# A two-layer block on one core: ScalarE's spread of the compact scores and its norm of the summed output one level sooner, the last key-norm selector one level later

## The chip, the cores and the metric

The kernel runs on one core of one Trainium2 chip. The metric is the device time of one execution in microseconds (us). TensorE (PE, with its weight loads as PEld), VectorE (DVE), ScalarE (ACT), GpSimd (POOL) and SyncE (SP) each run their own instructions in program order and wait for one another by semaphores.

## What is computed

The input has 8 sequences of 1024 tokens with 128 features. The first layer is a gated linear attention with 8 heads of 64, the second a mixture of 8 experts with two chosen per token and a shared expert. Both are added to the input through a layer norm:

```python
def attention(x, ...):                       # layer norm inside, gamma and beta drawn
    q, k, v = xn @ Wq, xn @ Wk, xn @ Wv      # 8 heads of 64
    alpha = sigmoid(xn @ Wa + ba)
    k = k / max(norm(k), 1e-12)
    S_t = alpha_t[:, None] * S_{t-1} + k_t[:, None] * v_t[None, :]
    o_t = q_t @ S_t                          # scan over the 1024 tokens
    return concat(o) @ Wo + x

x = x + layernorm(attention(layernorm(x)))
x = x + layernorm(experts(layernorm(x)) + shared(layernorm(x)))
```

## The kernel before

The tokens are cut into 16 groups of 512 (NG = 16, four tiles of 128). The attention stage goes through the groups in order; the experts follow as a second stage, which the change doesn't touch. The heads are taken in four pairs; a half c of a group holds two of them (pairs 2c and 2c+1). A half runs through seven levels l = 0 to 6, which double the reach of the scan from 1 to 64 tokens. So a step is (g, c, l), and a group has 14 of them, (0,0) to (0,6) and (1,0) to (1,6).

In each step TensorE makes the scores of a level for both pairs (`level`, into one of two PSUM banks), and VectorE multiplies queries and keys by the gates (`update`, line 917). Up to level 4 VectorE also merges the scores into a compact tile AC (`merge`). ScalarE brings the scores into the full tile AT: `spread` (line 799, two instructions) copies AC into it, and `place` (line 790) adds levels 5 and 6. TensorE's `level` of the next half's step 0 waits for `place` of level 5 (`pl(g, c - 1, l + BLOCKS)`), since it writes the same bank. `within_tiles` waits for `place` of level 6.

Beside the levels every engine works through items that the table `BESIDE` hands out by step. An item is (kind, how many groups later, number): "k", "q" and "a" are projections of the next or the same group into one of two banks PJ, which ScalarE evacuates (`take`, lines 757, 763, 769); "v" is a value projection, which VectorE scales by the key norms (`scale_values`, line 957); "s" is the selector that sums the squares of the keys (eight small matmuls, line 635), which VectorE reads with `key_squares`; "r" and "kv" feed the running state; "f" adds what the states give, "o" is the output projection, "x", "l" and "t" serve the norms and the router. Below, q0, q1, a0 to a3 are the projections of the next group in the steps (1,2) to (1,6), and V0, v0 to v3 the scalings and projections of the values of the group itself. A projection waits until the item two places before it has left its bank (`bank_free`). So v1 waits for V0 and a1 for the evacuation of q1.

ScalarE's order is written out by the loop over the steps: in a step of level 6 first `spread` and `place` of level 5, then the items of the step, then `place` of level 6. At (1,4) it applies the norm of the summed output of the group before (`apply(PLAIN[ATTENDED], ...)`, line 429 on OSUM), whose statistics VectorE makes at (1,2) and whose roots GpSimd makes after them (`roots`, lines 421 to 424).

GpSimd's order within a group is: `key_norms(g, 0)`, the roots of the coming and of the fed norm, `gate_products(g, 1)`, `key_norms(g, 1)` (line 873), two runs `one_run(g, 2)` and `one_run(g, 3)` (line 854), the remainder of the input (line 440), the roots of the attended norm, then a wait for the norm of OSUM and the sum into X (line 898), then `first_half(g + 1)`: `one_run(g + 1, 0)`, `one_run(g + 1, 1)` and `gate_products(g + 1, 0)` (line 867). `one_run(g, p)` waits for the evacuations of q and of a of pair p. `scale_values(g, 0)`, that is V0, waits for `key_norms(g, 1)`.

Of the kernel before, what the change touches and what calls it, by code (L numbers as in the profile page):

```python
# [30 lines left out]
NG = B * SEQ // GT  # L31
# [15 lines left out]
BLOCKS = LEVELS.index(32)  # L47
# [179 lines left out]
def build(nc, x, Wq, Wk, Wv, Wa, ba, Wo, gamma, beta, gate_w, w_gate, w_up, w_down, sw_gate, sw_up, sw_down,  # L227
# [4 lines left out]
    with top:  # L232
# [70 lines left out]
        def add_residual(v, s, bank, slot, n):  # L303
            v.wait_ge(s.wo_done, n)
            nc.vector.tensor_tensor(OSUM[:, :, :], bank[:, :].rearrange("p (t d) -> p t d", d=D), X1[:, slot, :, :], ALU.add).then_inc(s.wo_read, 1)
            v.wait_ge(s.wo_read, n)

        def by_tile(w, i):
            return w[:, i, 0:EF].rearrange("p (t u) -> p t u", u=P)

        def by_unit(w, i):
            return w[:, i, 0:EF].rearrange("p (u t) -> p t u", t=FT)
# [59 lines left out]
        with att:  # L372
# [53 lines left out]
            def apply(row, src, dst):  # L426

                for t in range(NT):
                    last = nc.scalar.activation(dst(t), src(t), ACT.Identity, scale=RSA[:, row, t:t + 1], bias=NBA[:, row, t:t + 1])
                return last  # L430
# [46 lines left out]
            with nc.Block() as block:  # L477
                s = A[0]
# [57 lines left out]
                def _(v):  # L536
# [9 lines left out]
            BESIDE = {(0, 0): [("r", -1, 2), ("r", -1, 3), ("w", -1, 2)],  # L546
# [40 lines left out]
            with nc.Block() as block:  # L587
                s = A[1]
# [153 lines left out]
                def _(act):  # L742
# [39 lines left out]
                    def place(g, c, l):  # L782

                        sz = LEVELS[l]
                        act.wait_ge(s.lv_done, lv(g, c, l, 1))
                        if sz < CB:
                            act.wait_ge(s.spread, half(g, c) + 1)
                        for b in range(0, P, 2 * sz):
                            got = bank_of(g, c, l)[b:b + sz, :, 0:2 * NT * sz].rearrange("p h (n i) -> p h n i", i=sz)
                            last = nc.scalar.activation(AT[b:b + sz, :, :, :, b + sz:b + 2 * sz].rearrange("p h j t i -> p h (j t) i"), got, ACT.Copy)  # L790
                        last.then_inc(s.placed, 1)

                    def spread(g, c):

                        if half(g, c):
                            act.wait_ge(s.within_done, 2 * half(g, c))
                        act.wait_ge(s.merged, mg(g, c, BLOCKS - 1))
                        for b in range(0, P, CB):
                            last = nc.scalar.activation(AT[b:b + CB, :, :, :, b:b + CB].rearrange("p h j t i -> p (h j t) i"),
                                                        AC[b:b + CB, :, :, :, :].rearrange("p h j t i -> p (h j t) i"), ACT.Copy)  # L800
                        last.then_inc(s.spread, 1)

                    def fed_tiles(g):

                        act.wait_ge(s.x2_root, g + 1)
                        apply(PLAIN[FED], tile_of(g), lambda t: XH2[:, t, :]).then_inc(s.xh2_ready, 1)

                    for it in LEADING:
                        take(it)
                    for g, c, l in STEPS:  # L810
                        if l == NL - 1:
                            spread(g, c)
                            place(g, c, BLOCKS)
                        for it in plan[g, c, l]:
                            take(it)
                        if l == NL - 1:
                            place(g, c, l)
                        if (c, l) == (0, 2):
                            act.wait_ge(s.in_root, g + 1)
                            apply(PLAIN[COMING] if g == NG - 1 else TWICE, tile_of(g + 1), lambda t: XHAT[:, t, :]).then_inc(s.xhat_ready, 1)  # L820
                        elif (c, l) == (0, 3) and g >= 2:
                            fed_tiles(g - 2)
                        elif (c, l) == (1, 4) and g:
                            act.wait_ge(s.out_root, g)
                            apply(PLAIN[ATTENDED], lambda t: OSUM[:, t, :], lambda t: OSUM[:, t, :]).then_inc(s.normed, 1)
                        elif (c, l) == (1, 1) and g < NG - 1:
                            if g:
                                act.wait_ge(s.wo_read, g)
                            apply(PLAIN[COMING], tile_of(g + 1), lambda t: X1[:, (g + 1) % 2, t, :]).then_inc(s.x1_ready, 1)
                        if (g, c, l) == (NG - 2, 1, 0):  # L830
                            act.wait_ge(s.exp_in, 1)
                            nc.scalar.activation(LG[:, OPENING, :], LG[:, OPENING, :], ACT.Exp).then_inc(s.exp_done, 1)
                        if g == NG - 1 and c and l in (2, 3):
                            act.wait_ge(load_ffn, 8 * 16)
                            nc.scalar.activation(by_tile(GUH, l - 2), by_unit(GUR, l - 2), ACT.Copy)
                            nc.scalar.activation(GUH[:, l - 2, EF:], GUR[:, l - 2, EF:], ACT.Copy)
# [67 lines left out]
                def _(v):  # L904
                    link = Link(v, s.link)

                    def update(g, c, l, i):

                        p, sz = 2 * c + i, LEVELS[l]
                        v.wait_ge(s.lv_done, lv(g, c, l, i))  # L910
                        if l:
                            v.wait_ge(s.t_ready, 7 * half(g, c) + l)
                        else:
                            v.wait_ge(s.q_one, g * NP_ + p + 1)
                        z = halves(p, sz)
                        run = run_products(p, sz).unsqueeze(3).broadcast_to([P, 2, GT // sz // 2, sz])
                        nc.vector.tensor_tensor(z, z, run, ALU.mult).then_inc(s.up, 1)  # L917
# [65 lines left out]
                    for g, c, l in STEPS:  # L983
                        for i in range(2):
                            update(g, c, l, i)
                        if (c, l) == (1, 0) and g:
                            add_residual(v, s, OB[0], (g - 1) % 2, g)
                        if (c, l) == (1, 0):
                            scale_values(g, 3)
                        elif (c, l) == (0, 3):  # L990
                            key_squares(g, 2)
                        if l < BLOCKS:
                            merge(g, c, l)
                        if (c, l) == (0, 0) and g >= 2:
                            v.wait_ge(s.x_new, g - 1)
                            statistics(link, FED, tile_of(g - 2), s.x2_stat)
                        elif (c, l) == (0, 1) and g:
                            states(g - 1, 1)
                        elif (c, l) == (0, 3):
                            key_squares(g, 3)  # L1000
                        elif (c, l) == (0, 5):
                            scale_values(g, 0)
                        elif (c, l) == (0, 6):
                            scale_values(g, 1)
                            scale_values(g, 2)
                        elif (c, l) == (1, 1):
                            states(g, 0)
                        elif (c, l) == (1, 2) and g:
                            statistics(link, ATTENDED, lambda t: OSUM[:, t, :], s.out_stat)
                        elif (c, l) in ((1, 4), (1, 5)) and g < NG - 1:  # L1010
                            key_squares(g + 1, l - 4)
                        elif (c, l) == (1, 6) and g < NG - 1:
                            v.wait_ge(s.in_root, g + 1)
                            statistics(link, COMING, tile_of(g + 2), s.in_stat)
                        if (g, c, l) == (NG - 2, 0, 5):
                            centre(link, OPENING, s.exp_in)
                        elif (g, c, l) in OPENING_PARTS:
                            v.wait_ge(s.exp_done, 1)
                            v.wait_ge(load_ffn, 8 * 16)
                            route(link, OPENING_PARTS.index((g, c, l)), opening, s.routed)  # L1020
# [8 lines left out]
        with moe:  # L1029
# [83 lines left out]
            with nc.Block() as block:  # L1113
                s = M[0]
# [282 lines left out]
            with nc.Block() as block:  # L1397
                s = M[1]
# [69 lines left out]
```

## Time and profile before

| what | value |
|---|---|
| runs | 1446.25 us median of 3 (1439.25 to 1449.1) |
| profiled execution | 1438.9 us, its span 1437.1 us |
| granted TensorE clock, mean | 0.972 |
| busy: PE, PEld | 1299.8 us (90%), 1041.1 us (72%) |
| busy: DVE, ACT, POOL | 1011.5 (70%), 819.8 (57%), 859.9 us (60%) |
| the attention stage | from 43.5 us (first level) to about 865 us of the span |

The span is that of the profiled execution from its first to its last instruction; 1.8 us lie around it. The busy shares are means over two stages: only the attention stage holds the steps that change. In the timeline each row is an instruction or a merged run of equal ones, with its start, its length and, in brackets, the idle time of its engine before it and what ended that.

### The profile page before, as it was taken

Reading aid. Unit: us, or ns where it says so; the run is one execution under the profiler, and the core shown is the slowest. Engines: PE = TensorE matmul, PEld = TensorE weight load, DVE = VectorE, ACT = ScalarE, POOL = GpSimd, SP = SyncE. Lnnn points to the kernel's source line nnn. Section 1 sums busy time; section 2 is a strip of 40 time slices with the busy share of each in tenths; the row PEclk is TensorE's granted clock in tenths of the full one; section 3 lists DMA queues with packets and bytes.
Section 4 is the critical chain, followed back from the end, with each engine's and each line's share of the span. In section 5 each row is a group of like instructions: output and inputs, shape, how many; then the busy total and the mean of one; then the engine's idle time right before and its main releaser. Section 6 shows DMA issues by size and latency. Waiting matters only on the chain. (4 is left out here: it accounts for less than half of the span.)

```text
span 1437.1 us, 49286 instructions
## 1 busy us (share of the span) xinstructions
PE 1299.8 (90%) x20656; PEld 1041.1 (72%) x20656; DVE 1011.5 (70%) x2161; ACT 819.8 (57%) x1512; POOL 859.9 (60%) x934
## 2 busy tenths in 40 slices
PE   1899999999999999999999886789999999999997
PEld 0677877877787777787778775567777777777775
DVE  0687878778787877877878877766565666665564
ACT  2456565565556556556555663356666666665564
POOL 2654575476467457547646715466676667676665
PEclk9899999999999999999999988899999999999998
DMA  8000000000000000000000000000000000000000
GB/s 225 12 4 3 4 3 3 3 3 4 3 4 3 3 3 4 3 4 3 4 3 3 4 3 1 1 8 8 9 8 8 7 7 7 7 14 8 7 8 16
DMA packets 17687, 15.56 MB, mean 11 GB/s; under 512 B 2784, under 2 KB 14928, under 8 KB 17488
## 3 DMA queue, kind: packets, MB, share of 16 engines
q1 hardware_dynamic: 17488, 12.65, 3.1%
q8 instruction: 156, 2.56, 0.7%
q14 instruction: 43, 0.35, 0.1%
HBM read 8.45 MB, written 4.19 MB: 9 GB/s over the span
## 5 line engine op out<-in xcount | busy, mean ns | idle before, releaser
L1311 POOL TENSOR_TENSOR HGL<-HG,HGH 128x512 fp32r<-128x512 f32 x224 | 289.6, 1297 | 175.9 <-ACT HGH L1256 172.1
L917 DVE TENSOR_TENSOR Z<-Z,TT 128x512 f32<-128x512 f32 x384 | 281.8, 773 | 100.6 <-PE L L679 79.3
L1347 DVE TENSOR_TENSOR TU<-SG,U 128x512 f32<-128x512 f32 x176 | 119.8, 681 | 146.6 <-PE U L292 81.2
L1263 ACT ACTIVATE SG<-G 128x512 f32<-128x512 f32 x224 | 133.1, 594 | 116.8 <-PE G L292 116.8
L1256 ACT ACTIVATE HGH<-HG 128x512 fp32r<-128x512 f32 x224 | 140.8, 629 | 60.9 <-DVE HG L1351 56.6
L1351 DVE TENSOR_TENSOR HG<-TU,C 128x512 f32<-128x512 f32 x176 | 120.9, 687 | 6.1
L757 ACT ACTIVATE Z<-PJ 128x512 f32<-128x512 f32 x64 | 38.4, 600 | 150.5 <-PE PJ L292 150.5
L676 PEld LDWEIGHTS L<-Z 64*64 64x64 f32 x6144 | 105.0, 142 | 22.6 <-DVE Z L917 10.2
L290 PE MATMUL PJ<-XH,WL 128*128 128x512 f32 x192 | 94.3, 491 | 28.6 <-PEq L477 17.0
L676 PE MATMUL L<-Z 64*64 64x32 f32 x6144 | 116.0, 227 | 2.3 <-DVE Z L917 2.3
L854 POOL TENSOR_TENSOR Z<-Z,AL 128x512 f32<-128x512 f32 x64 | 92.0, 1458 | 38.5 <-ACT Z L763 34.2
L421 POOL TENSOR_SCALAR VAR<-MVA 128x4 f32<-128x4 f32 x47 | 19.8, 421 | 155.0 <-DVE MVA L409 152.8
L940 DVE COPY_PREDICATED AC<-MASK,L 128x512 f32<-128x512 uint32 x128 | 110.0, 859 | 1.1
L290 PE MATMUL G<-XH,GUL 128*128 128x512 f32 x224 | 95.5, 426 | 8.2 <-PEq L1113 4.2
L1210 PE MATMUL Y<-HGH,WDL 128*128 128x512 f32 x224 | 94.0, 420 | 8.0 <-POOL HGL L1311 7.2
L290 PE MATMUL U<-XH,GUL 128*128 128x512 f32 x224 | 91.3, 408 | 9.6 <-DVE TU L1347 9.5
L867 POOL TENSOR_TENSOR TT<-TT 128x256 f32<-128x256 f32 (+2 forms) x192 | 86.7, 452 | 15.1
L873 POOL TENSOR_TENSOR RN<-N,HALF 128x16 f32<-128x16 f32 x32 | 94.2, 2944 | 0.0
L291 PE MATMUL U<-XL,GUH 128*128 128x512 f32 x224 | 89.8, 401 | 0.0
L291 PE MATMUL G<-XL,GUH 128*128 128x512 f32 x224 | 89.2, 398 | 0.0
L292 PE MATMUL U<-XH,GUH 128*128 128x512 f32 x224 | 89.1, 398 | 0.0
L292 PE MATMUL G<-XH,GUH 128*128 128x512 f32 x224 | 89.0, 397 | 0.0
(187 smaller groups left out, 3193.9 us busy)
## 6 DMA issues: line engine op xcount, KB each, us to landing
out<-X SPq DMA_DIRECT2D x16, 256.0 KB, 2.3
GUR<-in_L_ffn_w_gate SPq DMA_DIRECT2D x1, 704.0 KB, 17.8
GUR<-in_L_ffn_w_up SPq DMA_DIRECT2D x1, 704.0 KB, 6.7
WD<-in_L_ffn_w_down SPq DMA_DIRECT2D x1, 704.0 KB, 6.4
X<-in_L_attn_x SPq DMA_DIRECT2D x1, 256.0 KB, 3.1
Z<-in_L_attn_Wq SPq DMA_DIRECT2D x1, 256.0 KB, 3.2
Z<-in_L_attn_Wk SPq DMA_DIRECT2D x1, 256.0 KB, 3.9
Z<-in_L_attn_Wv SPq DMA_DIRECT2D x1, 256.0 KB, 4.1
```

The costliest lines, as they stand in the source:

```text
L290: nc.tensor.matmul(out, wl, xh, start=True, stop=False)
L291: nc.tensor.matmul(out, wh, xl, start=False, stop=False)
L292: return nc.tensor.matmul(out, wh, xh, start=False, stop=True)
L676: last = nc.tensor.matmul(out, keys(p, h, cols), seconds, start=True, stop=True)
L873: nc.gpsimd.tensor_tensor(RN[:, c, :, :].rearrange("p t h -> p (t h)"), N2[:, c, :, :].rearrange("p t h -> p (t h)"), HALF[:, 0:NT * 4], A ...
L917: nc.vector.tensor_tensor(z, z, run, ALU.mult).then_inc(s.up, 1)
L940: nc.vector.copy_predicated(out, mask, got).then_inc(s.merged, 1)
L1256: nc.scalar.activation(HGH[0:rows, n % RING, :], HG[0:rows, n % RING, :], ACT.Copy).then_inc(s.hgh_done, 1)
L1263: nc.scalar.activation(SG[0:rows, n % 2, :], G[n % 2][0:rows, :], ACT.Silu).then_inc(s.silu_done, 1)
L1311: nc.gpsimd.tensor_tensor(HGL[0:rows, n % RING, :], HG[0:rows, n % RING, :], HGH[0:rows, n % RING, :].bitcast(F32), ALU.subtract).then_inc ...
L1347: nc.vector.tensor_tensor(TU[:, n % 2, :], SG[:, n % 2, :], U[n % 2][:, :], ALU.mult).then_inc(s.tu_done, 1)
L1351: nc.vector.tensor_tensor(HG[:, n % RING, :], TU[:, n % 2, :], C[j][:, :], ALU.mult).then_inc(s.hg_done, 1)
```

## The change

Three moves, with no instruction added or removed. First, the selector ("s", 0, 3) goes from the items of step (0,3) to those of step (0,4), behind "f", and VectorE's `key_squares(g, 3)` from (0,3) to (0,4). Its place in the order of the PJ banks stays the same, since "f" uses none. Second, `spread` of the first half is called at the head of step (0,5) instead of (0,6), and `spread` of the second half in step (1,5), ahead of the evacuation of a1, instead of at the head of (1,6); in the last group, which has no a1, at the end of (1,5). Third, the norm of the summed output is applied at the end of (1,3) instead of (1,4).

```diff
-                      (0, 3): [("s", 0, 2), ("q", 0, 3), ("s", 0, 3)],
-                      (0, 4): [("f", -1, 1), ("v", 0, 0), ("x", -2, 0)],
+                      (0, 3): [("s", 0, 2), ("q", 0, 3)],
+                      (0, 4): [("f", -1, 1), ("s", 0, 3), ("v", 0, 0), ("x", -2, 0)],
...
                     for g, c, l in STEPS:
+                        if (c, l) == (0, BLOCKS):
+                            spread(g, c)
                         if l == NL - 1:
-                            spread(g, c)
                             place(g, c, BLOCKS)
                         for it in plan[g, c, l]:
+                            if (c, l) == (1, BLOCKS) and it[0] == "a":
+                                spread(g, c)
                             take(it)
+                        if (g, c, l) == (NG - 1, 1, BLOCKS):
+                            spread(g, c)
                         if l == NL - 1:
                             place(g, c, l)
...
-                        elif (c, l) == (1, 4) and g:
+                        elif (c, l) == (1, 3) and g:
                             act.wait_ge(s.out_root, g)
                             apply(PLAIN[ATTENDED], lambda t: OSUM[:, t, :], lambda t: OSUM[:, t, :]).then_inc(s.normed, 1)
...
-                        elif (c, l) == (0, 3):
+                        elif (c, l) == (0, 4):
                             key_squares(g, 3)
```

## Rows read from the trace of the kernel before

**Rows 1.** Who waited for whom, whole run: us in total, times, longest.

```profile
PE L L669 <- ACT AT L790: 22.4, 15, 1.5
DVE V L957 <- POOL RN L873: 3.3, 7, 0.9
```

**Rows 2.** Timeline, ScalarE, end of group 8: start us, us, engine, line, operation.

```profile
488.96 0.60 ACT L763 ACTIVATE Z<-PJ 128x512 f32<-128x512 f32 x1 [1.65 <-PE PJ L292]
489.45 1.64 ACT L429 ACTIVATE OSUM<-OSUM,NBA,RSA 128x128 f32<-128x128 f32 x4
490.99 0.58 ACT L763 ACTIVATE Z<-PJ 128x512 f32<-128x512 f32 x1
492.62 0.69 ACT L769 ACTIVATE AL<-PJ,BA 128x512 f32<-128x512 f32 x1 [1.05 <-PE PJ L292]
493.21 2.11 ACT L799 ACTIVATE AT<-AC 64x1024 f32<-64x1024 f32 x2
495.42 1.18 ACT L790 ACTIVATE AT<-L 32x512 f32<-32x512 f32 x2
```

**Rows 3.** Timeline, the other engines in the same stretch.

```profile
486.84 0.64 POOL L424 TENSOR_TENSOR NBA<-NBA,RSA 128x4 f32<-128x4 f32 x1
490.11 0.39 PE L292 MATMUL PJ<-XH,WH 128*128 128x512 f32 x1
491.17 1.28 POOL L898 TENSOR_TENSOR X<-X,OSUM 128x512 f32<-128x512 f32 x1 [3.68 <-ACT OSUM L429]
491.62 0.50 PE L290 MATMUL PJ<-XH,WL 128*128 128x512 f32 x1 [0.33 <-ACT Z L763]
492.40 2.97 POOL L854 TENSOR_TENSOR Z<-Z,AL 128x512 f32<-128x512 f32 x2
493.25 2.68 DVE L917 TENSOR_TENSOR Z<-Z,TT 128x512 f32<-128x512 f32 x2 [1.75 <-PE L L679]
496.75 1.13 PE L669 MATMUL L<-Z 64*64 64x32 f32 x64 [1.50 <-ACT AT L790]
```

**Rows 4.** Timeline, group 8 around V0.

```profile
461.39 1.08 PE L713 MATMUL OB<-Z,S 64*64 64x128 f32 x32
462.96 2.93 POOL L873 TENSOR_TENSOR RN<-N,HALF 128x16 f32<-128x16 f32 x1
465.92 0.69 DVE L957 TENSOR_TENSOR V<-PJ,RN 128x512 f32<-128x512 f32 x1 [0.36 <-POOL RN L873]
466.67 0.50 PE L290 MATMUL PJ<-WH,XL 128*128 128x512 f32 x1 [0.20 <-DVE V L957]
```

**Rows 5.** Timeline, group 9 around V0.

```profile
513.68 2.93 POOL L873 TENSOR_TENSOR RN<-N,HALF 128x16 f32<-128x16 f32 x1
518.36 0.68 DVE L957 TENSOR_TENSOR V<-PJ,RN 128x512 f32<-128x512 f32 x1
```

**Rows 6.** Busy time by stretch: us, PE, PEld, DVE, ACT, POOL busy, granted clock, DMA.

```profile
493.40:496.75 3.35, 1.85 (x17) 1.21 (x13) 3.32 (x7) 3.21 (x5) 3.35 (x3) 1.00 0.02 5
496.80:500.20 3.40, 3.40 (x104) 2.98 (x108) 3.05 (x9) 2.96 (x5) 2.93 (x8) 1.00 0.02 5
507.80:511.20 3.40, 3.40 (x82) 3.22 (x78) 2.49 (x6) 2.69 (x8) 3.09 (x6) 1.00 0.02 5
511.30:514.60 3.30, 3.30 (x78) 2.87 (x73) 2.00 (x3) 1.61 (x5) 2.99 (x6) 0.50 0.00 0
818.50:821.80 3.30, 1.75 (x15) 1.26 (x17) 2.80 (x4) 2.14 (x6) 2.91 (x6) 1.00 0.00 0
821.90:825.20 3.30, 3.30 (x89) 2.97 (x87) 2.27 (x6) 0.15 (x1) 3.13 (x3) 0.50 0.02 5
```

**Rows 7.** Line 854 on its own: duration ns min/median/max.

```profile
L854 POOL TENSOR_TENSOR Z<-Z,AL x64: 1267/1282/1796, 39.0 to 826.4; 128x512 f32<-128x512 f32 x64
```

**Rows 8.** Timeline, ScalarE and GpSimd in the last group.

```profile
848.11 2.70 ACT L835 ACTIVATE GUH<-GUR 128x1408 fp32r<-128x1408 f32 x1
849.14 0.20 POOL L424 TENSOR_TENSOR NBA<-NBA,RSA 128x4 f32<-128x4 f32 x1
```

## The prediction

> **What bounds the kernel now.** I read the page first (its table stands above), then the waits of the whole run, then two full groups of the timeline, 8 and 9, and then the same places in all sixteen groups. The page alone misleads here: PE is 90% busy, and one would look for its waits and add them up. The largest regular one in the attention stage is at the head of each group: `level` of step (0,0) stands for `place` of level 5, 22.4 us in 15 boundaries, 1.5 each [rows 1]. The timeline shows what makes `place` late. ScalarE evacuates q0, applies the norm of OSUM until 491.09, only then evacuates q1, waits 1.05 us for a1 from PE, evacuates it, then spreads for 2.11 us and places until 496.60; PE follows at 496.75 [rows 2, 3]. The change aims at this chain: it puts the spread into the 1.05 us and the norm into the 1.65 us of idle time before q0 [rows 2].
>
> But a second chain runs through GpSimd. From the norm of OSUM it goes without a gap of more than 0.1 us: sum into X at 491.17, two one-runs from 492.40 to 495.37, gate products, key norms, roots, gate products again, and `key_norms(g, 1)` from 513.68 to 516.61 [rows 3, 5]. In group 8 the same chain ends at 465.89, and V0 starts 0.03 us later, released by it; PE's v1 waits for V0 and starts at 466.67 [rows 4]. VectorE names GpSimd as the last releaser of V0 in 7 groups [rows 1] (2, 3, 4, 6, 8, 10 and 13). In five (5, 7, 9, 12, 14) V0 comes 1.75 to 2.04 us after GpSimd is done, as in group 9: 518.36 against 516.61 [rows 5]; in 11 it is 0.5, in 1 and 15 more than 3.5. These late groups, 11 among them, and no other are those in which PE ran at the lower of its two clocks during step (0,4): 0.50 from 511.3 to 514.6, right after a stretch with the two selectors and q3, in which PE counts as busy throughout [rows 6]. There are eight such falls. So a group is set by PE where the clock fell and by GpSimd where it did not. From V0 to the next gate products both kinds take the same time, about 27.7 us to the start of the second one-run and 29.4 to its end.
>
> **The change, part by part.**
>
> *Spread and norm of the second half.* The roots are ready at 487.48 [rows 3], ScalarE is free at 488.96 - 1.65 = 487.31 [rows 2]. So the norm runs from 487.5 to 489.14, q0 from 489.14 to 489.74 (0.18 later; behind it wait the selector of pair 1 and the one-run of pair 0, both with over 0.3 us to spare). PE ends q1 at 490.50 [rows 3], so q1 is out at 491.13 instead of 491.57, and a1's projection loses its 0.33 us wait [rows 3]. The spread takes 491.13 to 493.24, a1 follows until 493.93 (0.62 later than today's 493.31), `place` of level 5 starts 0.10 behind it as now and ends at 495.21 instead of 496.60. **PE's step (0,0) comes 1.39 us sooner**, its wait falls from 1.5 to about 0.1.
>
> *What this does to GpSimd.* The sum into X starts at 489.2 and the first one-run is done at 491.8. The second waits for a1: 493.97. Today it starts at 492.40 + 1.27 = 493.67 [rows 3, 7]. So the 2 us that the norm gains are lost again at a1, and 0.3 more. The run itself may get shorter: it takes 1.70 of the pair's 2.97 us, beside VectorE's two updates, which take 2.68 us there [rows 3], against 1.27 at best [rows 7]; those updates would now be mostly over. It ends between 495.24 and 495.67 against 495.37. I take +0.1 us in each of the 7 groups that GpSimd sets, with -0.13 and +0.30 as ends: **+0.7 us** (-0.9 to +2.1).
>
> The Trainium skill (SBUF — State Buffer, Who interferes with whom) says that a DVE instruction with two SBUF inputs and a GpSimd instruction that reads SBUF exclude each other for a whole instruction. The 1.70 against 1.27 us agrees; by that rule alone the low end, -0.13, would hold and the term would be -0.9 us.
>
> So V0 stays where it is in those 7 groups. PE arrives at v1 1.39 us sooner and stands there: its wait of 0.20 us [rows 4] grows to about 1.7. **The stall moves from (0,0) to v1.** Only groups with slack at GpSimd gain: 5 × 1.39, 0.5 in group 11, 1.39 each in 1 and 15, together **-10.3 us**.
>
> *Spread of the first half.* ScalarE has nothing to do in step (0,5): its items are "o" and "v". Between the old and the new place no instruction lies, so this move changes nothing.
>
> *The selector.* PE's eight small matmuls, VectorE's read and their number stay; level 4 starts about 1 us sooner, and v0 where it did. `key_norms(g, 1)` needs that read. In group 8 "f" ends at 462.47 [rows 4]; brought forward by 1 us and followed by the selector it would put the read at about 462.6, and with the 1.39 us at 461.2, before GpSimd begins at 462.96. Without that cover each 0.1 us of lateness would cost 0.1 in 7 groups. What the selector's move does change is the stretch before the falls of the clock: s2, q3 and s3 no longer stand in a row. I expect the eight falls at (0,4) to go. A fall delays V0 by about 1.7 us (1.75 late in group 9, 0.03 in group 8) [rows 4, 5]. Beyond the 1.39 us that gives the rest of the slack, about 0.55 in five groups, and the whole 1.7 in 1 and 15, where GpSimd has more slack than both together: **-6.2 us**.
>
> *New falls.* The wait of 1.7 us before v1 follows the output tiles. The clock fell behind one such lull (PE busy 1.75 of 3.30 us, then 0.50), and not behind the boundary wait (1.85 of 3.35, then 1.00) [rows 6]. So it can go either way: ends 0 and 13 groups. A fall there slows v1 and the steps behind it, which lie between V0 and a1, where nothing is spare: the price is the full 1.7 us. I take 6 of 13 groups: **+10.2 us** (0 to +22).
>
> *The end of the stage.* In the last group the norm would stand before the second large copy, which now starts at 848.11, but its roots are there at 849.34 only [rows 8]: ScalarE idles and all behind it, the last spread and places, comes **+1.2 us** later.
>
> Sum: 0.7 - 10.3 - 6.2 + 10.2 + 1.2 = -4.4 us, from 1438.9 to 1434.5. The median of the runs is 7.35 us above the profiled execution; I carry that over: 1446.25 - 4.4 = 1442.
>
> **The rivals.**
>
> *No new falls.* The lull at v1 is as short as the boundary wait, and that never dropped the clock in 15 boundaries [rows 1, 6]. Then the 10.2 us go: 1432.
>
> *PE alone binds.* The wait before (0,0) is the largest regular one, and the slack of GpSimd may be larger than the names show. Then each boundary gives 1.39 us: 15 × 1.39 - 1.2 = 19.7, so 1426.6. Against it: V0 within 0.03 us of GpSimd in 7 groups.
>
> *A fall in every group.* The lull repeats at the same place in each group, and the clock fell after the lull at 818.5 [rows 6]: 13 × 1.7 instead of 6 × 1.7 gives +11.9, so 1454. The Trainium skill (TensorE: Matmul & The Clock Gate, Part 1) says that the lower clock is the default and that activity holds the higher one. By that rule the fall at 821.9 is what the lull should cause; the boundary wait, after which the clock stayed, does not show it.
>
> *Slower: ScalarE stands on the roots.* The norm now sits before q0. If the roots come later by w than at 487.48, then q0, q1, the spread and a1 are late by nearly w, and through the second one-run GpSimd's whole chain is, in 13 groups. Line 424 alone takes 0.64 us there and 0.20 elsewhere [rows 3, 8]. It decides from w = 18.7 / 13 = 1.4 us on, where the 1442 pass 1460.7; at 1.6 the time is 1442 + 21 = 1463. Against it: GpSimd is idle ahead of these roots.
>
> **How the numbers follow.** The likeliest, falls that move, 0.45 (1436 to 1450); no falls 0.27; PE alone 0.09; a fall in every group 0.10; the roots 0.09. A measurement of this kernel can tell about 1% (14.5 us) from no change. Faster than 1431.8: PE alone and about half of the case without falls, 0.22. Slower than 1460.7: the roots, and a little of the falls in every group, 0.11. The rest, 0.67, is within. The range from 1428 to 1456 leaves out most of PE alone, the roots, and the edges of the others, together just under 0.2.
>
> **What would show it.** Right: `level` at (0,0) waits under 0.4 us for `place`; the second one-run waits some 2 us for a1 (line 769); V0 follows `key_norms` by 0.03 us in nearly all groups; PE waits about 1.7 us for V0 at v1; no lower clock during (0,4). Wrong: V0 no longer released by GpSimd with a group under 50 us, or the one-run's wait ending well before 493.97 in group 8's terms. The term I know least is the clock behind v1.

## The result, and the profile after

The changed kernel takes 1420.13 us (median of 4 runs, 1415.12 to 1421.11), against 1443.8 us for the kernel before in the same session. The ratio is 0.9832 (95% interval 0.9802 to 0.9863): 1.7% faster, below the stated range of 1428 to 1456 us. The profiled execution has a span of 1413.3 us against 1437.1, and a mean granted clock of 0.980 against 0.972.

The end of group 8, which [rows 2] and [rows 3] show of before, now looks so. First ScalarE on the timeline (start us, us, engine, line, operation, idle time before it and its releaser):

```profile
475.85 1.65 ACT L429 ACTIVATE OSUM<-OSUM,NBA,RSA 128x128 f32<-128x128 f32 x4 [0.21 <-POOL NBA L424]
477.40 0.59 ACT L763 ACTIVATE Z<-PJ 128x512 f32<-128x512 f32 x1
478.98 0.60 ACT L763 ACTIVATE Z<-PJ 128x512 f32<-128x512 f32 x1 [0.98 <-PE PJ L292]
479.47 2.11 ACT L799 ACTIVATE AT<-AC 64x1024 f32<-64x1024 f32 x2
481.61 0.69 ACT L769 ACTIVATE AL<-PJ,BA 128x512 f32<-128x512 f32 x1
482.19 1.17 ACT L790 ACTIVATE AT<-L 32x512 f32<-32x512 f32 x2
```

The norm stands before q0, the spread before a1, and `place` ends sooner. The other engines in the same stretch (from line 835 on the lines of after are 5 higher: L859 is L854 of before, L922 is L917, L872 is L867):

```profile
477.57 1.28 POOL L903 TENSOR_TENSOR X<-X,OSUM 128x512 f32<-128x512 f32 x1 [1.76 <-ACT OSUM L429]
477.82 3.27 DVE L922 TENSOR_TENSOR Z<-Z,TT 128x512 f32<-128x512 f32 x2 [0.79 <-PE L L679]
478.81 1.73 POOL L859 TENSOR_TENSOR Z<-Z,AL 128x512 f32<-128x512 f32 x1
481.25 1.32 DVE L922 TENSOR_TENSOR Z<-Z,TT 128x512 f32<-128x512 f32 x2
482.38 1.35 POOL L859 TENSOR_TENSOR Z<-Z,AL 128x512 f32<-128x512 f32 x1 [1.83 <-ACT AL L769]
483.51 1.14 PE L669 MATMUL L<-Z 64*64 64x32 f32 x64
483.68 1.04 POOL L872 TENSOR_TENSOR TT<-AL 128x512 f32<-128x512 f32 x1
```

PE no longer waits at (0,0), and the second one-run waits 1.83 us for a1 (1.7 to 2.1 in the groups 3 to 14). Three things are new. VectorE's two updates of (1,6) take 1.32 us instead of 2.68 [rows 3], since they are nearly over when the second one-run starts. That run takes 1.35 us, and the gate product behind it 1.04; in the same place of the trace of before that product reads

```profile
495.33 1.49 POOL L867 TENSOR_TENSOR TT<-AL 128x512 f32<-128x512 f32 x1
```

But the meeting of the two engines isn't gone. It has moved ahead by a step: VectorE's updates of (1,5) take 3.27 us now, beside the sum into X and the first one-run, which takes 1.73. Before, GpSimd stood waiting for the norm at that point, and the same updates took

```profile
489.38 1.29 DVE L917 TENSOR_TENSOR Z<-Z,TT 128x512 f32<-128x512 f32 x2 [0.67 <-PE L L679]
```

GpSimd has room for it there, since its second one-run waits 1.83 us for a1 in any case.

Then V0 of the same group, which [rows 4] show of before:

```profile
451.27 2.93 POOL L878 TENSOR_TENSOR RN<-N,HALF 128x16 f32<-128x16 f32 x1
454.24 0.69 DVE L962 TENSOR_TENSOR V<-PJ,RN 128x512 f32<-128x512 f32 x1 [0.58 <-POOL RN L878]
454.99 0.50 PE L290 MATMUL PJ<-WH,XL 128*128 128x512 f32 x1 [0.41 <-DVE V L962]
```

V0 starts 0.03 us behind the key norms. It does so in every group but the first (0.14). PE's own waits between 60 and 820 us of the span (us in total, times, longest) take the place of [rows 1]:

```profile
PE PJ L290 <- DVE S L979: 14.1, 14, 1.1
PE PJ L650 <- ACT KTOK L779: 8.6, 15, 0.6
PE PJ L290 <- DVE V L962: 7.2, 14, 0.7
PE L L669 <- ACT AT L790: 1.6, 8, 0.2
```

The 22.4 us at the head of the groups are 1.6. V0 costs PE 7.2 us, about 0.5 a group, not 1.7. What grew more is the wait for VectorE's states in step (0,2), ahead of V0: 14.1 us, where the same stretch of the trace of before has

```profile
PE PJ L290 <- DVE S L974: 5.8, 14, 0.5
```

Step (0,4) of group 9, at the lower clock before [rows 6], is at the full one (columns: PE, PEld, DVE, ACT and POOL busy, granted clock, DMA); the two windows of group 15 below it show the first fall that is left in the stage behind group 0:

```profile
501.00:504.40 3.40, 3.17 (x85) 2.77 (x83) 1.64 (x3) 2.75 (x4) 3.40 (x3) 1.00 0.03 5
815.20:818.60 3.40, 2.29 (x87) 2.12 (x84) 3.40 (x10) 2.04 (x2) 0.00 (x0) 0.99 0.02 5
818.60:822.00 3.40, 3.40 (x108) 3.23 (x102) 3.33 (x14) 2.35 (x4) 1.87 (x2) 0.51 0.02 5
```

**Where the 23.8 us of the span went.** The time between V0 of one group and V0 of the next is cut at two points: V0 to the start of the second one-run, that start to the end of `key_norms(g, 1)` (GpSimd's chain), and that end to V0 (the lateness of V0). Summed over the 15 boundaries, from the timelines:

| piece | before | after | difference |
|---|---|---|---|
| start to V0 of group 0 | 63.9 | 63.1 | -0.8 |
| V0 behind the key norms | 18.1 | 0.5 | -17.6 |
| GpSimd's chain | 337.7 | 321.8 | -15.9 |
| V0 to the second one-run | 409.3 | 416.8 | +7.6 |
| V0 of group 15 to the end | 608.1 | 611.0 | +2.9 |

These are single traces. Over the traces of all kernels here the first piece varies from 61.3 to 66.7 us and the last from 608.0 to 612.4, so a difference of 1 to 3 us there is weak evidence.

### The profile page after: what moved, and what is told of

It is laid out like the page before. It is cut to its first block and busy times, and to the rows that moved or that the text cites. A ratio compares the mean times of both kernels' runs of the same rounds, so it can differ in the third digit from the quotient of the medians.

```text
span 1413.3 us, 49286 instructions
## 1 busy us (share of the span) xinstructions
PE 1291.6 (91%) x20656; PEld 1028.8 (73%) x20656; DVE 1022.1 (72%) x2161; ACT 818.2 (58%) x1512; POOL 847.4 (60%) x934
## 5 line engine op out<-in xcount | busy, mean ns | idle before, releaser
L922 DVE TENSOR_TENSOR Z<-Z,TT 128x512 f32<-128x512 f32 x384 | 286.6, 786 | 79.1 <-PE L L679 58.6
L859 POOL TENSOR_TENSOR Z<-Z,AL 128x512 f32<-128x512 f32 x64 | 88.7, 1396 | 65.2 <-ACT Z L763 34.2
L676 PEld LDWEIGHTS L<-Z 64*64 64x64 f32 x6144 | 100.4, 136 | 28.7 <-issue 15.6
L421 POOL TENSOR_SCALAR VAR<-MVA 128x4 f32<-128x4 f32 x47 | 25.2, 535 | 153.4 <-DVE MVA L409 151.2
L676 PE MATMUL L<-Z 64*64 64x32 f32 x6144 | 111.3, 222 | 2.7 <-DVE Z L922 2.7
L872 POOL TENSOR_TENSOR TT<-TT 128x256 f32<-128x256 f32 (+2 forms) x192 | 86.0, 448 | 15.0
```

Of the source, the lines that this page charges most:

```text
L676: last = nc.tensor.matmul(out, keys(p, h, cols), seconds, start=True, stop=True)
```

## The experiments

### Which part does it

Six kernels hold one or two of the three moves. The edits are those of the change, taken back in part; `spread` covers both halves.

> The selector's move alone; spread and norm stand where they stood before. Theory A (the selector's old place makes the clock fall, the two ScalarE moves shorten GpSimd's chain): no lower clock during (0,4) in any group, V0 follows the key norms by 0.03 us in nearly all groups, groups of 50.1 to 50.8 us, PE still waits 1.5 us at (0,0); about 13 us off, ratio 0.991. Theory B (PE's wait at (0,0) is the whole gain, and the clock followed from it): falls as before, 1.00.

> The spread alone. Theory A: 50.2 us in a group without a fall as without the norm's move, and the falls during (0,4) stay in about half of the groups at 1.2 us: ratio about 0.995.

> The norm alone. Theory A: 49.8 us in a group without a fall as without the spread's move, falls during (0,4) in about half of the groups at 1.6 us: ratio about 0.996.

> Selector and spread moved, the norm at (1,4) as before. Theory A: the place of level 5 ends about 0.95 us sooner than before, a1 about 1.06 later, the second one-run 0.7 later; its collisions with VectorE's updates are partly gone; groups of about 50.2 us, no falls at (0,4): ratio 0.990. Theory B: 0.95 of the 1.5 us are gone in 15 boundaries: 0.990 too, with V0 not released by GpSimd.

> Selector and norm moved, the spread of the second half behind a1 as before. Theory A: a1 is out about 0.3 us sooner than in the kernel before, the second one-run starts about 0.7 us sooner, but PE still waits about 1.3 us at (0,0), so that a group is PE's at about 50.2 us; no falls at (0,4); ratio 0.990. Theory B: PE's wait is what counts, and only 0.2 us of it is gone: 0.997.

> Spread and norm moved, the selector at its old place. Theory A: PE waits under 0.4 us at (0,0) and GpSimd's chain from the second one-run to the end of the second key norms takes about 21.3 us as in the changed kernel, but the clock falls during (0,4) come back in about half of the groups at 1.2 us each: ratio about 0.989. Theory B: no falls, as fast as the changed kernel, 0.983.

Measured against the kernel before, with what the traces show (V0 to the next second one-run, its median, and the chain from there to the end of the second key norms in groups without a lower clock, both in groups 3 to 14; the lateness of V0, summed over groups 1 to 15; the falls of the clock at step (0,4) in the groups 1 to 15):

| moves | ratio (95%) | V0 to one-run | chain without falls | V0 late, sum | falls |
|---|---|---|---|---|---|
| none | 1 | 27.7 | 22.4 to 23.1 | 18.1 | 8 |
| selector | 0.9922 (0.9892 to 0.9953) | 27.7 | 22.4 to 23.1 | 0.5 | 0 |
| spread | 0.9924 (0.9901 to 0.9947) | 28.5 | 21.6 | 13.3 | 7 |
| norm | 1.0074 (1.0053 to 1.0095) | 27.0 | 21.2 to 21.5 or 22.4 to 22.5 | 37.2 | 4 |
| selector, spread | 0.9904 (0.9873 to 0.9935) | 28.5 | 21.6 to 21.9 | 0.5 | 0 |
| selector, norm | 0.9873 (0.9836 to 0.9910) | 27.0 | 22.6 to 22.8 | 0.5 | 0 |
| spread, norm | 0.9901 (0.9864 to 0.9939) | 28.0 | 21.3 to 21.8 | 8.6 | 4 |
| all three | 0.9832 (0.9802 to 0.9863) | 28.0 | 21.3 to 21.7 | 0.5 | 0 |

The selector's row confirms that move as forecast: no fall at (0,4), V0 at 0.03 us everywhere, the chain untouched. The rows with the spread but not the norm show a1 later (28.5) and the chain some 0.9 us shorter; the norm brings a1 sooner (27.0 with the selector). What the spread gives at the chain it takes at a1 (0.8), and the norm gives more than half of that back (28.0).

**The miss: the norm alone is slower by 0.7%.** It shortens the chain too, in about half of the groups, but without the spread PE still waits 1.2 to 1.5 us at (0,0), so now PE is the later of the two at V0. Its trace in group 5, where the clock did not fall (the lines are those of before):

```profile
312.75 2.95 POOL L854 TENSOR_TENSOR Z<-Z,AL 128x512 f32<-128x512 f32 x2
313.10 3.15 DVE L917 TENSOR_TENSOR Z<-Z,TT 128x512 f32<-128x512 f32 x2 [0.94 <-PE L L679]
316.17 0.68 DVE L957 TENSOR_TENSOR V<-PJ,RN 128x512 f32<-128x512 f32 x1
316.90 0.50 PE L290 MATMUL PJ<-WH,XL 128*128 128x512 f32 x1 [1.60 <-DVE V L957]
```

The key norms are done at 312.78 and GpSimd goes on with its next two one-runs. VectorE's two updates of (0,5) stand ahead of V0 in its order; coming only now, they run beside the one-runs and take 3.15 us, against 1.29 in group 4, where they began before the key norms' end. So V0 is 3.39 us late and PE waits 1.6. Being 0.3 us on the wrong side of GpSimd goes with over 3 us lost. To test that, V0 was put ahead of the updates, in the kernel with the norm alone:

```diff
                     for g, c, l in STEPS:
+                        if (c, l) == (0, 5):
+                            scale_values(g, 0)
                         for i in range(2):
                             update(g, c, l, i)
...
-                        elif (c, l) == (0, 5):
-                            scale_values(g, 0)
```

> The kernel with the norm's move alone, and V0's scaling ahead of VectorE's two updates of step (0,5) instead of behind them. With the norm alone V0 came 3.39 us behind the key norms in many groups without a lower clock: the updates of (0,5) began 0.35 us after the key norms' end and took 3.15 us beside the two one-runs. If that order on VectorE is what cost the time, V0 follows the key norms by 0.03 to 0.3 us in all groups without a lower clock, the sum of these waits falls from 37 us to under 10, and the time falls from 1452.6 us to some 1425 to 1437 (ratio 0.988 to 0.996). If PE was late there in any case, V0 gains but the groups stay at 51.2 us and the ratio at 1.005 to 1.01.

The ratio was 1.0031 (1.0010 to 1.0051). The lateness fell from 37.2 to 12.9 us in all (under 10 were expected), and the ratio missed the 0.988 to 0.996 that go with it. The updates, now behind V0, still meet the one-runs: V0 to the next second one-run grew from 27.0 to between 28.4 and 29.6, 401 to 430 us in all, and the lower clock came at (0,4) in more groups (1, 4, 5, 8, 9, 10, 11, 13 and 15). The order on VectorE explains where V0 stands, not why those groups are long. They are PE's, with the updates slowed and the clock falling. Which of the two weighs more there stays open.

### What shortens the chain: the meeting of VectorE and GpSimd

Theory A: the chain is shorter since a later second one-run no longer runs beside VectorE's updates of (1,6). Its rival C: a1 simply wants to be sooner, and letting it out between the two instructions of the spread would win almost all of its delay back.

```diff
-                                spread(g, c)
+                            first = (c, l) == (1, BLOCKS) and it[0] == "a"
+                            if first:
+                                spread(g, c, [0])
                             take(it)
+                            if first:
+                                spread(g, c, [CB])
```

> The changed kernel with the second half's spread cut in two: first instruction, a1, second instruction. a1 is out about 1 us sooner, so from V0 to the second one-run it takes 27.05 us instead of 28.0, and place of level 5 ends where it does in the changed kernel. Theory A (what the moves gain at GpSimd is that its ops no longer meet VectorE's updates of step (1,6)): the one-run meets them again, its length goes from 1.31-1.46 back to about 1.7, the chain from 21.5 to about 22.6, a group stays at about 49.6 us, ratio to the kernel before 0.983 to 0.986, no better than the changed kernel. Theory C (a1's late evacuation costs its full 0.95 us in each group): groups of about 48.6 us, some 13 us faster than the changed kernel, 0.975.

The ratio was 0.9864 (0.9846 to 0.9883). V0 to the one-run is 27.04 instead of 28.0, and the chain 22.6 instead of 21.3 to 21.7. The end of group 8 in its trace shows why (L864 is the one-run, L927 the update, L877 the gate product):

```profile
484.28 2.39 DVE L927 TENSOR_TENSOR Z<-Z,TT 128x512 f32<-128x512 f32 x2
484.43 1.70 POOL L864 TENSOR_TENSOR Z<-Z,AL 128x512 f32<-128x512 f32 x1 [0.85 <-ACT AL L769]
486.08 1.49 POOL L877 TENSOR_TENSOR TT<-AL 128x512 f32<-128x512 f32 x1
```

Now the updates run beside the one-run again: 2.39 us, 1.70 and 1.49, much as before the change (2.68, 1.70 and 1.49). The 0.95 us won at a1 is gone in the chain. C falls.

Next, work that is used nowhere was added to VectorE at (1,6), where the first gate product runs: two products of two SBUF tiles of 128x512, or six statistics over one SBUF tile of 128x128 each.

```diff
+                            for again in range(2):
+                                link(nc.vector.tensor_tensor(SCO[:, :], SCI[:, 0, :], SCI[:, 1, :], ALU.mult))
...
+                            for again in range(2):
+                                link([nc.vector.bn_stats(SCO[:, 6 * t:6 * t + 6], SCI[:, 0, t * P:(t + 1) * P]) for t in range(3)][-1])
```

> The changed kernel with two more VectorE instructions in step (1,6) behind its updates, each a product of two SBUF tiles of 128x512 into a third (results unused), which lie beside the second one-run and the first gate product. Theory A: GpSimd's chain gets 0.6 to 0.9 us longer in each group, as those two ops are held up again, 9 to 13 us in all, ratio to the kernel before about 0.991; by VectorE's time alone 0 to 5 us. Compare with the next run.

> As the run before, but the two additions are three statistics instructions each over one SBUF tile, about as long in all (1.2 us). Theory A: GpSimd's one-run and gate product keep their lengths (1.31-1.46 and 1.04 us), VectorE's delay costs at most 0 to 5 us in all: 0.983 to 0.987, less than the two-input additions. Rival (VectorE's lateness, not the meeting of the two engines, is what made the chain long): as slow as the two-input additions.

The ratios were 1.0198 (1.0149 to 1.0247) and 1.0005 (0.9974 to 1.0035). First the kernel with the products, then that with the statistics (L1022 is the added work, L875 the gate product):

```profile
511.55 3.23 DVE L1022 TENSOR_TENSOR SCO<-SCI 128x512 f32<-128x512 f32 x2
512.74 1.49 POOL L875 TENSOR_TENSOR TT<-AL 128x512 f32<-128x512 f32 x1
```

```profile
400.10 1.39 DVE L1022 BATCH_NORM_STATS2 SCO<-SCI 128x6 f32<-128x128 f32 x6
401.30 1.03 POOL L875 TENSOR_TENSOR TT<-AL 128x512 f32<-128x512 f32 x1
```

Beside the products the gate product takes 1.49 us, beside the statistics 1.03. The statistics also write less than the products, 6 columns where those write 512. That isn't what matters: in the changed kernel V0's scaling writes 128x512 too, but from PSUM and one SBUF tile, and the one-run beside it takes 1.27 to 1.28 us in all groups but the first, its undisturbed length [rows 7]. In groups without a fall the chain is 1.5 us longer with the products and 0.17 with the statistics. Of the 1.5, some 0.5 is the gate product itself; the rest is spread over the later gate products and a wait of 0.5 to 0.7 for key squares that VectorE, 3 us later now, reads late. Both ratios are worse than expected (0.991, and 0.983 to 0.987), and they say less about the meeting: in both kernels other groups have the lower clock for 7 to 17 us at a time from step (0,2) on, where VectorE's lateness reaches PE. So lateness, the rival, has a price of its own: with the statistics, which leave the one-run and the gate product as they were, it eats up what the change had won.

### The clock behind v1

One of the forecast's two largest terms was new falls behind a lull at v1. One more GpSimd instruction (a 128x512 product that nothing uses) ahead of the second key norms brings back the lull that was forecast.

```diff
+                        link(nc.gpsimd.tensor_tensor(SCO[:, :], SCI[:, 0, :], SCI[:, 1, :], ALU.mult))
                         key_norms(g, 1)
```

> The changed kernel with one more GpSimd instruction per group (a product of two scratch tiles of 128x512, about 1.04 us, result unused), right before the second key norms. If GpSimd sets every group, each gets 1.04 to 1.2 us longer (16 groups, 15 to 18 us), V0 still follows the key norms by 0.03 us, and PE's wait for V0 at v1 grows from 0.4-0.6 to about 1.6 us. This also shows what the forecast meant: with such a lull the clock falls behind v1 in about half of the groups (another 9 us) by the forecast, in none by theory A. If PE sets the groups instead, nothing: 0.983.

The ratio was 1.0014 (0.9987 to 1.0041). The chain and the groups up to 14 are 1.7 us longer, with V0 0.03 us behind the key norms: GpSimd sets the groups. That is more than the 1.04 to 1.2 us expected, since the added product takes 1.27 and the key norms behind it 3.26 instead of 2.93. PE's wait for V0 (L966 here) and the windows around it in group 8:

```profile
471.05 0.50 PE L290 MATMUL PJ<-WH,XL 128*128 128x512 f32 x1 [2.08 <-DVE V L966]
```

```profile
468.00:471.40 3.40, 1.31 (x11) 1.08 (x10) 0.80 (x2) 2.11 (x3) 3.40 (x2) 1.00 0.00 0
471.40:474.80 3.40, 3.40 (x51) 2.97 (x49) 1.89 (x3) 0.00 (x0) 1.34 (x2) 1.00 0.00 0
```

PE is busy 1.31 of 3.40 us and the clock stays at 1.00, in this group and in all others from 1 to 14. The term is refuted even with the lull that it presumed. The stretch before seven of the eight falls of before (groups 1 to 14) is another, in which PE counts as busy for all of 3.40 us. So it is with spread and norm but the old selector, group 6,

```profile
350.50:353.90 3.40, 3.40 (x83) 3.21 (x76) 2.62 (x6) 2.68 (x7) 3.09 (x6) 1.00 0.03 7
353.90:357.30 3.40, 3.40 (x97) 3.29 (x96) 2.25 (x4) 1.45 (x4) 3.01 (x7) 0.50 0.02 5
```

PE has s2, q3 and s3 in a row there, and then the clock is 0.50. That the selector's place decides these falls is shown by taking it back; why the clock falls behind such a row stays open. Of the kernels with the selector's move, only those with added work on VectorE and the one that moves the first key norms, below, have a fall at (0,4) in groups 1 to 14.

### The end of the stage

In the last group the norm goes back to (1,4), so that ScalarE doesn't stand for its roots.

```diff
-                        elif (c, l) == (1, 3) and g:
+                        elif (c, l) == ((1, 4) if g == NG - 1 else (1, 3)) and g:
```

> The changed kernel, but in the last group alone the norm stays at (1,4), behind the second large copy. Theory: the 2.9 us that the end of the stage lost come back by 1.2 us (the wait for the roots), or by all if the fall of the clock behind them goes as well; groups 0 to 14 as in the changed kernel. A rival, that the end lost its time to the fall alone: no change.

The ratio was 0.9837 (0.9816 to 0.9858), the same as all three moves give, as the rival had it, and the stretch behind V0 of group 15 took 610.3 us against 611.0, a difference that single traces can't tell from chance (608.8 with one more GpSimd instruction). What is seen of the wait in the changed kernel is 0.72 us:

```profile
822.46 0.20 POOL L424 TENSOR_TENSOR NBA<-NBA,RSA 128x4 f32<-128x4 f32 x1
822.70 1.65 ACT L429 ACTIVATE OSUM<-OSUM,NBA,RSA 128x128 f32<-128x128 f32 x4 [0.72 <-POOL NBA L424]
```

So at most 0.7 of the 2.9 us is seen as the norm's place. The rest was not settled; the windows above show the lower clock in that group.

### Two ways to use what is left

GpSimd stands about 2 us for a1. The first key norms were put there, ahead of the second one-run.

```diff
                     def first_half(g):
                         one_run(g, 0)
+                        key_norms(g, 0)
                         one_run(g, 1)
...
-                        key_norms(g, 0)
```

> The changed kernel with the first key norms of a group (2.93 us on GpSimd) ahead of the second one-run, into the time in which GpSimd waits for a1. The second one-run starts about 1.7 us later, the chain behind it is 2.93 us shorter, so V0 could come 1.2 us sooner. If GpSimd alone set the groups: 48.3 us each, 17 us less than the changed kernel. PE's wait at v1 is only 0.4 to 0.6 us, so theory A expects PE to take over at about 49 us: 6 to 8 us less, ratio to the kernel before about 0.978.

A miss: the ratio was 1.0183 (1.0119 to 1.0246). The chain gets as short as 20.1 us where the clock does not fall, but V0 to the one-run takes 30.3 to 30.4 in the same groups, so that the two together are 50.4. And in ten groups the lower clock came in steps (0,2) to (0,4), for 7 to 14 us. PE's waits (60 to 820 us) show work that came late, VectorE's states, at 23.3 us instead of 14.1; whether that is what made the clock fall was not tested:

```profile
PE PJ L290 <- DVE S L979: 23.3, 14, 1.8
```

The other way takes 4.1 us of gate products out of the chain, behind the one-runs:

```diff
-                        gate_products(g, 1)
                         key_norms(g, 1)
                         one_run(g, 2)
                         one_run(g, 3)
+                        gate_products(g, 1)
```

> The changed kernel with GpSimd's second gate products behind the second pair of one-runs instead of ahead of the second key norms. Theory A (GpSimd's chain sets every group of the changed kernel, but the next limit lies close behind): the key norms can start as soon as the last key squares are read, which is 0.46 us before they start now (group 8: read at 450.81 to 450.95, start at 451.27), so each group gets some 0.4 us shorter although 4.1 us leave the chain: 15 x 0.4 = 6 us, ratio 0.979, and V0 follows the key norms by 0.03 us still. PE's wait for V0 at v1 shrinks from 0.41-0.62 to 0.1-0.2. Rival P (PE's way is longer than the chain as soon as anything leaves it, and VectorE's updates meet other GpSimd work): group 49.5 as now or longer, ratio 0.983 to 0.99. Theory B (the chain has slack behind it of a whole us or more): group under 48.5, ratio under 0.973.

The ratio was **0.9768 (0.9742 to 0.9795)**, 1412.54 us: faster than all three moves alone. GpSimd now waits for the last key squares instead of setting the pace (timeline of group 8, then a line of GpSimd's waits):

```profile
449.20 0.17 DVE L951 TENSOR_SCALAR N<-PJ 128x8 f32<-128x8 f32 x1 [0.40 <-PE PJ L635]
449.44 2.93 POOL L878 TENSOR_TENSOR RN<-N,HALF 128x16 f32<-128x16 f32 x1 [3.70 <-DVE N L951]
452.41 0.69 DVE L962 TENSOR_TENSOR V<-PJ,RN 128x512 f32<-128x512 f32 x1 [0.25 <-POOL RN L878]
453.15 0.50 PE L290 MATMUL PJ<-WH,XL 128*128 128x512 f32 x1
```

```profile
POOL RN L878 <- DVE N L951: 59.4, 16, 5.1
```

V0 still follows the key norms by 0.03 us, PE's wait at v1 is gone, and groups take 49.26 and 48.98 us in turn instead of 49.78 and 49.28. Of the 4.1 us only 0.3 to 0.5 a group comes out. Behind GpSimd's chain PE's own way, here through the last selector and VectorE's read of it, stands that close.

## Why the prediction was wrong

The direction of the likeliest case was right, and its size was not: -4.4 us forecast, -23.8 in the profiled execution. Two terms of the sum make most of the difference: new falls of the clock that never came, and GpSimd's chain, which was taken as nearly fixed and got shorter.

- **Right: what bounds the kernel.** The wait at (0,0) fell to 0.2 us or less, the second one-run waits 1.7 to 2.1 us for a1, and V0 is bound to GpSimd in nearly all groups. The lateness of V0, forecast at -10.3 - 6.2 = -16.5 us (the addends of the first make -10.2), came out at -17.6. The selector ends the falls at (0,4): with it alone there are none of the eight.
- **Failed: the new falls behind v1, +10.2 us forecast, 0 measured.** The lull that was to cause them is 0.4 to 0.6 us, not 1.7, because V0 comes sooner with the shorter chain and PE's way from (0,0) to (0,5) became 0.6 to 0.8 longer (17.13 and 17.25 to 17.75 and 18.0 us in groups without a fall): PE, sooner at (0,2), stands there 0.9 to 1.1 us for VectorE's states instead of 0.3 to 0.5. So the stall moved to V0 only in part. Nor does a lull of 2.1 us cause falls (the kernel with one more GpSimd instruction). The one pair of windows that spoke for them [rows 6] was misread. The fall at 821.9 is the one at (0,4) of group 15, among the eight already put down to the selectors, and its lull is a wait ahead of s3, not for V0:

```profile
820.75 1.05 PE L635 MATMUL PJ<-SELH,KSQ 128*128 128x2 f32 x8 [1.55 <-DVE N L946]
```

- **Mis-sized: GpSimd's chain, +0.7 us forecast, -15.9 + 7.6 = -8.3 measured.** That a1 comes 0.3 us later was right. The shorter second one-run was seen and given 0.13 us at best after that delay. The chain shrank by 1.17 us a group (groups 2 to 14, from the timelines: 22.67 to 21.51): one-run 0.36, first gate product 0.45, the other products 0.19, roots 0.17. The step that failed is the low end: it let one instruction profit from the end of the meeting and carried the others over at their old durations, though the first gate product, right behind it, took 1.49 us and met the same updates. For the other products and the roots no run singles out the cause. By the Trainium skill (SBUF — State Buffer, Who interferes with whom) a VectorE instruction with two SBUF inputs and a GpSimd instruction that reads SBUF contend. The runs with added work agree: 1.49 us beside such products and 1.03 beside statistics with one input.
- **Mis-sized: the end of the stage,** +1.2 forecast, +2.9 measured, of which 0.7 is seen as a wait for the norm's roots.
- **The rivals.** Without the new falls the forecast would have been 1432, 14.6 us less than before. The profiled execution is 9.2 us shorter still, and all but 0.2 of that is the chain; the other pieces nearly cancel. "PE alone binds" gave 1426.6 by the wrong mechanism: V0 is still released by GpSimd. ScalarE standing on the roots did not happen: 0.21 us in group 8.

The three moves were also priced one by one and added. They don't add: the norm costs 0.7% alone, and beside the other two it gains (0.9904 to 0.9832).

## What to carry to other kernels

When a move separates a VectorE instruction from a GpSimd one that ran beside it, price every instruction of both queues in that stretch anew, not only the one moved: at its undisturbed duration where it now runs alone, and longer where it meets the other engine at its new place, as the updates of (1,5) did. Where two chains meet at one instruction, first find how far the second lies behind the first: taking 4.1 us from the leading chain brought 0.3 to 0.5 here, and where the norm alone let VectorE's updates come 0.3 us behind it, V0 lost over 3. A term for a change of clock needs a place in the same stage where the clock did fall behind the same kind of stretch.

## What was not expected of the hardware

- The granted clock went from 1.00 to 0.50 behind a stretch in which PE counts as busy all the time (s2, q3, s3 in a row), and stayed at 1.00 behind one in which PE was busy 1.31 of 3.40 us. So the fuller of the two stretches was followed by the fall, and the emptier was not.
- The forecast took from [rows 6] that the wait at (0,0) does not drop the clock. With the selector's move alone it did so in four groups (1, 4, 14 and 15), for 3.4 us each, right behind that wait, and with selector and norm in two.
- In kernels where VectorE is late in steps (0,0) to (0,2), the lower clock lasts 7 to 17 us, where the falls at (0,4) of before lasted 3.4.
